# Latent attention in an eight-stage network: which of two DMA queues copies q and which copies k

### What is the reference?

```python
kv_d = lin(x, W_kvD)
q_d = lin(x, W_qD)
k_c, q_c, v = lin(kv_d, W_kU), lin(q_d, W_qU), lin(kv_d, W_vU)
k_r = rope_interleaved(lin(x, W_rk))
q_r = rope_interleaved(lin(q_d, W_rq))
k = concatenate([k_c.reshape(B, T, H, 8), k_r.reshape(B, T, H, 8)], axis=-1)
q = concatenate([q_c.reshape(B, T, H, 8), q_r.reshape(B, T, H, 8)], axis=-1)
scores = einsum('bqhd,bkhd->bhqk', q, k) / sqrt(16)
probs = softmax(where(causal, scores, -inf), axis=-1)
attn = einsum('bhqk,bkhd->bqhd', probs, v.reshape(B, T, H, 16)).reshape(B, T, 256)
return lin(attn, W_o)
```

### Which lines change?

The two loops over the pairs trade engines. SyncE now runs `stage_q`, GpSimd `stage_k`; each keeps the waits that its copies need (q: both parts of a half made, both `q_own` buffers zeroed; k: the first part of a half). `stage_k` and `stage_q` themselves are the same, as are the semaphores that TensorE waits for.

```diff
@@ SyncE
                 nxt.load(sp)
                 for half in range(2):
                     for kind, low in enumerate((nope_low, rope_low)):
-                        sp.wait_ge(low, 2 * half + 1)
-                        stage_k(sp, 0, half_cols(half), first_staged if half == 0 else staged[0], (kind,))
-                stage_k(sp, 1, slice(0, T), staged[1])
+                        sp.wait_ge(low, 2 * half + 2)
+                        if half + kind == 0:
+                            sp.wait_ge(zeroed, 2)
+                        for j in range(PAIR):
+                            stage_q(sp, 0, j, half_cols(half), first_q_staged[j] if half == 0 else q_staged[0], (kind,))
+                stage_q(sp, 1, 0, slice(0, T), second_q_staged)
+                stage_q(sp, 1, 1, slice(0, T), q_staged[1])
                 for p in range(2, PAIRS):
                     sp.wait_ge(scores_made, (p - 1) * PUNITS * QT)
-                    stage_k(sp, p, slice(0, T), staged[p % 2])
+                    stage_q(sp, p, 0, slice(0, T), q_staged[p % 2])
+                    stage_q(sp, p, 1, slice(0, T), q_staged[p % 2])
@@ GpSimd
                 last.then_inc(v_filled, 1)
-                pool.wait_ge(zeroed, 2)
                 for half in range(2):
                     for kind, low in enumerate((nope_low, rope_low)):
-                        pool.wait_ge(low, 2 * half + 2)
-                        for j in range(PAIR):
-                            stage_q(pool, 0, j, half_cols(half), first_q_staged[j] if half == 0 else q_staged[0], (kind,))
-                stage_q(pool, 1, 0, slice(0, T), second_q_staged)
-                stage_q(pool, 1, 1, slice(0, T), q_staged[1])
+                        pool.wait_ge(low, 2 * half + 1)
+                        stage_k(pool, 0, half_cols(half), first_staged if half == 0 else staged[0], (kind,))
+                stage_k(pool, 1, slice(0, T), staged[1])
                 for p in range(2, PAIRS):
                     pool.wait_ge(scores_made, (p - 1) * PUNITS * QT)
-                    stage_q(pool, p, 0, slice(0, T), q_staged[p % 2])
-                    stage_q(pool, p, 1, slice(0, T), q_staged[p % 2])
+                    stage_k(pool, p, slice(0, T), staged[p % 2])
                     if 3 <= p < 7:
                         nxt.scale_up(pool, p - 3)
```

### What does the profiler show before the change?

The page is one execution under the profiler, slowest core; times in us unless marked ns, Lnnn a source line. Parts: engine busy times, 40 slices in busy tenths (PEclk is TensorE's granted clock), DMA queues, the critical chain, the costliest instruction groups (busy, mean ns, idle before and its releaser), DMA issues. The chain is left out here.

```text
span 1550.1 us, 27042 instructions
## 1 busy us (share of the span) xinstructions
PE 1467.6 (95%) x9520; PEld 1224.8 (79%) x9520; DVE 1053.5 (68%) x2019; ACT 863.2 (56%) x1962; POOL 551.9 (36%) x610
## 2 busy tenths in 40 slices
PE   9799989999999999999889999899999999997987
PEld 7678878888988888888556668688888888886976
DVE  3774556675675654444659873688888888887985
ACT  3533345565565533333467745566667666666744
POOL 0145543373343055455677353111011111101580
PEclk9899999999999999999999989999999999999999
DMA  4321101000001373320455330200000000001000
GB/s 162 105 80 55 55 21 56 1 20 20 0 1 43 109 175 94 89 77 27 92 80 74 44 75 1 69 11 22 12 10 20 20 10 10 20 1 45 14 1 27
DMA packets 70053, 71.56 MB, mean 46 GB/s; under 512 B 26104, under 2 KB 59224, under 8 KB 69968
## 3 DMA queue, kind: packets, MB, share of 16 engines
q1 hardware_dynamic: 64416, 64.73, 15.2%
q0 software_dynamic: 4704, 4.40, 2.4%
q10 hardware_dynamic: 848, 1.31, 0.2%
HBM read 59.77 MB, written 1.21 MB: 39 GB/s over the span
## 5 line engine op out<-in xcount | busy, mean ns | idle before, releaser
L2695 ACT ACTIVATE diff_att_probs<-psum,diff_att_neg_max 128x512 f32<-128x512 f32 x256 | 174.4, 696 | 26.6 <-DVE diff_att_neg_max L2765 26.6
L2765 DVE TENSOR_REDUCE diff_att_neg_max<-psum 128x2 f32<-128x1024 f32 x128 | 153.0, 1218 | 25.6 <-PE psum L2585 25.6
L1549 POOL TENSOR_TENSOR gqa_att_probs<-gqa_att_probs,gqa_att_inv_sum 128x128 f32<-128x128 f32 (+3 forms) x128 | 88.3, 722 | 146.9 <-DVE gqa_att_inv_sum L1709 146.9
L2606 PE MATMUL psum<-x_feat,diff_att_mixed_t 128*128 128x128 f32 x1024 | 125.5, 276 | 0.9 <-ACT diff_att_mixed_t L2701 0.8
L2606 PEld LDWEIGHTS psum<-x_feat,diff_att_mixed_t 128*128 128x128 f32 x1024 | 122.3, 193 | 4.6 <-issue 1.9
L585 POOL TENSOR_TENSOR ahead_w_hi<-ahead_w,ahead_zeros 128x512 fp32r<-128x512 f32 x16 | 16.7, 1041 | 272.9 <-DMA ahead_w<-in_L_attn_Wv 272.8
L1161 POOL TENSOR_TENSOR top_scaled<-top_scaled,top_wb 128x512 f32<-128x512 f32 x48 | 65.2, 1366 | 84.6 <-DVE top_scaled L1137 78.2
L1661 ACT ACTIVATE gqa_att_probs<-psum,gqa_att_neg_max 128x128 f32<-128x128 f32 (+3 forms) x128 | 66.5, 525 | 44.4 <-DVE gqa_att_neg_max L1703 44.4
L2777 DVE SCALAR_TENSOR_TENSOR diff_att_mixed<-diff_att_probs,diff_att_ratio 128x512 f32<-128x512 f32 x128 | 87.7, 747 | 1.1
L1137 DVE TENSOR_TENSOR top_scaled<-top_gate,psum 128x512 f32<-128x512 f32 x48 | 32.9, 687 | 77.3 <-PE psum L92 55.4
L1111 ACT ACTIVATE top_gate<-psum 128x512 f32<-128x512 f32 x48 | 28.6, 597 | 101.2 <-PE psum L92 101.2
(11 more groups left out here) (486 smaller groups left out, 4891.9 us busy)
## 6 DMA issues: line engine op xcount, KB each, us to landing
top_wb<-top_w_dram SPq DMA_DIRECT2D x16, 384.0 KB, 4.0
golden_wb<-golden_w_dram SPq DMA_DIRECT2D x8, 512.0 KB, 4.5
top_wb<-top_w_dram SPq DMA_DIRECT2D x16, 256.0 KB, 4.0
mla_att_k_feat<-mla_att_parts SPq DMA_DIRECT2D x56, 64.0 KB, 3.9
mla_att_q_own<-mla_att_parts POOLq DMA_DIRECT2D x112, 32.0 KB, 3.5
ahead_w_nat<-in_L_ffn_w SPq DMA_DIRECT2D x16, 192.0 KB, 3.0
ahead_w_nat<-in_L_ffn_v SPq DMA_DIRECT2D x16, 192.0 KB, 4.8
top_down_w<-in_L_ffn_w SPq DMA_DIRECT2D x1, 3072.0 KB, 11.2
```

What stands on the lines that cost most here:

```text
L1549: last = nc.gpsimd.tensor_tensor(tile, tile, inv_sum[:, s, qt:qt + 1].to_broadcast([P, (qt + 1) * P]), ALU.mult)
L2606: last = nc.tensor.matmul(bank[6][:, qt * P:(qt + 1) * P], mixed_t[:, u % 2, kt, qt * P:(qt + 1) * P], v_tok[:, head, b * QT + kt, :], sta ...
L2695: last = nc.scalar.activation(probs[:, qt, m, :], bank[2 * (qt % 2) + m], ACT.Exp, bias=neg_max[:, qt, m:m + 1], accum_out=row_sum[:, qt, ...
L2765: nc.vector.tensor_reduce(neg_max[:, qt, :], psum[:, 2 * (qt % 2):2 * (qt % 2) + 2, :], AX.X, ALU.max, negate=True).then_inc(maxed, 1)
```

### How fast was the old version?

| what | value |
|---|---|
| time, median of 3 (lowest to highest) | 1552.4 us (1550.39 to 1553.53) |
| the profiled execution's own time | 1551.87 us |
| its span | 1550.1 us |
| granted TensorE clock, mean | 0.982 |
| PE / DVE / ACT / POOL busy | 1467.6 / 1053.5 / 863.2 / 551.9 us |
| GpSimd's queue (q0): packets, MB | 4704, 4.40 |
| SyncE's queue (q1): packets, MB | 64416, 64.73 |
| L1992, the q copies, POOL x144 | 73.1 us busy, mean 516 ns |

### Faster or slower?

The edit cost 0.55% of the run time.

The kernel with the change takes 1560.99 us (median of 7, 1557.0 to 1563.51), the kernel before 1552.71 us beside it (median of 7, 1550.31 to 1556.82): a ratio of 1.0055, 95% interval 1.0039 to 1.0070, so about 8 us slower. The profiled execution took 1562.18 us, with a span of 1560.4 us and a granted clock of 0.978.

A forecast was written before the change was run, and what follows sets the result against it. The prediction took the latent attention to be bounded by TensorE once it runs, and by the staging of q and k before that. 1552.4 + 2.5 (opening) + 2 (later pairs) = 1557 us, range 1548 to 1580.

The forecast's parts named there:

- the opening is bound by the staging of q, and that SyncE makes it later: Opening: a q issue takes 511 ns on GpSimd, a k issue 589 on SyncE; 32 transfers come 2.5 us later.
- the slower landing of SyncE's queue, 2.6 us, eats its earlier start: Opening: SyncE's earlier start (760.94 against 762.15) about cancels against its queue's slower landing, 2.6 us.
- in the later pairs k comes early, q takes its place as the last to arrive, and the wait before pair 2 stays: Later pairs: q arrives last instead of k, and the one wait, 1.86 us at 804.90, stays.
- sixteen q copies take what eight k copies took, with 2 us added over six pairs: Later pairs: stretching goes mainly by bytes, sixteen half-sized transfers take what eight took; 2 us added over six pairs.
- sixteen copies at 1.212 us each might cost 30 us: Later pairs, if stretching goes by the transfer: 23.7 us against 18.7, 5 us a pair, 30 altogether, 1582 us.
- both engines no longer hold each other up: Opening and later pairs: the 1.86 us wait and part of the 3.77 us stand go, 1548 us; faster 0.17.

### Why was the prediction right, and which of its terms were off?

The prediction was 1557 us with slower as the likeliest case (range 1548 to 1580); measured were 1560.99 us against 1552.71, a ratio of 1.0055 (1.0039 to 1.0070). The direction was right, and so was that both the opening and the later pairs lose. The size was not: the forecast added 4.6 us and the change cost 8.3 us, and each of the two terms was little more than half of what the traces show. The main cause has two parts, both on SyncE's queue:

- **The opening, 4.6 us.** TensorE's third group of scores needs all 32 q copies of the first pair. Issued one behind the other they took 16.05 us on GpSimd (762.15 to 778.20) and 22.86 us on SyncE (762.39 to 785.25), 6.8 us more. SyncE began 0.6 us earlier relative to the stage's start, and what it issued was there sooner: the scores followed 1.4 us behind the end of its last issue of these 32, 3.0 us behind GpSimd's. 6.8 - 0.6 - 1.6 = 4.6 us. With the opening alone changed the kernel took 1555.67 us, ratio 1.0028 (1.0011 to 1.0045).
- **Pair 2, 3.6 us.** In the later pairs SyncE's issues of copies are stretched while copies of GpSimd's queue are in flight. With sixteen q copies there, each at least 0.624 us, SyncE ended at 808.60 us; TensorE waited 3.55 us instead of 1.86, and then ran the same 25 matmuls in 5.0 us instead of 3.5, with a granted clock of 0.66 instead of 1.00. With q on SyncE in the six later pairs alone the kernel took 1559.4 us, ratio 1.0055 (1.0035 to 1.0075). With GpSimd's later k copies left out of the change, every q issue of the last four pairs took 624 to 625 ns instead of up to 2912, the wait fell to 1.58 us with the clock full behind it, and the kernel took 1554.18 us, ratio 1.0012 (1.0002 to 1.0022).

Point by point:

**That the opening is bound by the staging of q, and that SyncE makes it later: right, but the term was mis-sized, 2.5 us for 4.6.** It took the price of one q copy from SyncE's k copies, 589 ns against GpSimd's 511. But a q copy has 8 rows and a k copy 16, and SyncE took 625 ns for 8 rows; with q copied in 16-row form the median was 589 ns. The issues also don't stand back to back on SyncE: they start 0.667 us apart, against 0.50 on GpSimd, so the difference is 0.167 us a copy and not 0.078, 5.3 us for 32. Two stretched issues (1.05 and 1.47 us) add most of the rest of the 6.8 us. The Trainium skill, in DMA: Bandwidth & Descriptors, section "Why a DMA increments its semaphore by 16 and not by 1", says that a copy on a hardware queue uses at most 16 engines, as many as divide its outer dimension, and that the issuing sequencer itself writes the rest of the semaphore's 16. An 8-row copy then needs that extra write and a 16-row copy doesn't; the 625 against 589 ns agree in direction, though no run shows the write itself.

**That the slower landing of SyncE's queue, 2.6 us, eats its earlier start: wrong in sign.** The 2.6 us were the median of SyncE's k copies of 32 and 64 KB, while the q copies of the first pair have 16 KB. In the change the landing gave back 1.6 us, as above. That need not be the queue's own speed: before, the DMA engines were busy to a share of 0.66 while TensorE waited for GpSimd's last copies (777.0 to 781.2 us), after to 0.18 (783.0 to 786.7), since GpSimd's copies had ended. The Trainium skill, in DMA: Bandwidth & Descriptors, section "Specifications", has the first byte of a transfer at about 0.6 us from SyncE and about 1 us from GpSimd; the landing times, which are not first bytes, show no such lead: the 32 KB k copies of the first pair landed in 2.3 us in the median from SyncE before and in 2.2 us from GpSimd after.

**That in the later pairs k comes early, q takes its place as the last to arrive, and the wait before pair 2 stays: right.** GpSimd needs 3.8 us for eight k copies, and had issued pair 2's by 796.55 us, SyncE its q copies by 808.60; the wait is for q and grew by 1.7 us.

**That sixteen q copies take what eight k copies took, with 2 us added over six pairs: near for a pair's copies, but the term was too small, 2 us for 3.6, and lay elsewhere.** Sixteen q copies took 12.3 to 15.4 us, where eight k copies had taken 10.4 to 14.3 beside GpSimd's q copies. The stretching does not fall evenly on each copy or each byte of SyncE's: four or five of the sixteen, mostly the fourth to seventh, are longer than 0.7 us, and nearly all the rest take 625 ns. What the runs show is that it goes with GpSimd's copies in flight. That is not all of it. While GpSimd issued the k copies of the first pair, sixteen of 32 KB, none of SyncE's 16 KB q copies from 763.2 to 773.2 us took more than 0.664 us. No run varies the bytes alone, so whether they play a part stays open. The prediction's term also had nothing for the clock, which took 1.5 us of the 3.6. Nor is the loss spread: it stands at pair 2, with 0.73 us of waiting before pair 4 as the only other. From pair 4 on SyncE's sixteen copies take 14.3 to 15.4 us of a period of 14.4 to 14.8, and end just in time, so TensorE sets the pace again. The Trainium skill, in DMA: Bandwidth & Descriptors, section "Issuing engines are not separate DMA queues", says that copies from all issuing engines run on the same 16 DMA engines and interleave; the two runs with GpSimd's later copies left out fit that: SyncE's issues of the last four pairs then stay at 624 to 625 ns in the change, and the median of its k issues fell from 1212 to 589 ns in the kernel before. That section of the Trainium skill also calls the sequencer's time for starting a transfer usually small beside the transfer; here it sets the end: SyncE's issues are 0.667 us apart and 48 of them take 33.9 us.

**That sixteen copies at 1.212 us each might cost 30 us: did not happen,** since the stretched issues aren't so many. **That both engines no longer hold each other up: did not happen either;** it is SyncE that is held, with issues of up to 4.3 us before and 2.9 us after while GpSimd's stay at 0.487 to 0.577 us, and it went on with the roles changed.

A first theory of the measured loss fell too: that SyncE comes to pair 2 late with a backlog of 48 opening copies. With only the later pairs changed there is no backlog, and pair 2 waited 6.5 us, the kernel taking 1559.4 us (ratio 1.0055, 1.0035 to 1.0075). With eight copies of the backlog moved to GpSimd the wait stayed at 3.18 us (1561.74 us): SyncE began on pair 2 2.7 us sooner, at 793.63 us, but its sixteen copies took 15.4 us instead of 12.3, beside GpSimd's k copies. What is open is what in the chip holds SyncE's issue back, a limit on copies under way, the load on the DMA engines or the order in which they serve two queues; no run tells these apart. GpSimd's queue is not the only companion: with none of its copies in flight single issues of 1.22 and 1.81 us fell beside 16 KB loads on an instruction queue, while other such loads stretched nothing. That the parts don't add (3.9 and 7.7 us alone, 8.3 together) is read from the traces: with the opening as before, GpSimd's opening q copies are still in flight, until 791.0 us, when SyncE starts on pair 2 at 785.02 us, and pair 2's sixteen q copies then take 18.9 us.

### What carries over to other kernels?

Where many small copies are staged, price a queue by the distance between the starts of its issues, for copies of the very shape that will stand there, and not by the issues of another shape. Look at what the other queue has in flight when a queue's issues stretch: here SyncE's issues stretched with k on it and with q on it alike, and eight copies moved to an idle GpSimd brought no gain (1561.74 us against 1560.99). A group of copies that ends just ahead of the matmuls costs nothing; one that ends late can be paid twice, as here at pair 2, where 1.7 us more of waiting brought 1.5 us more of matmuls at the lower clock.

### What did the runs show of the hardware that was not expected?

- SyncE's issue of an SBUF-to-SBUF copy took 625 ns in the median for 8 rows and 589 ns for 16, with rows of 2 KB and of 4 KB alike; GpSimd's took 511 ns for 8 rows and 487 for 16.
- Issues on SyncE were slower than on GpSimd for the same 8-row copies (0.667 us apart against 0.50), while what it issued was ready sooner (1.4 us behind the end of the last issue, against 3.0), with the DMA engines less busy meanwhile (a share of 0.18 against 0.66).
- In the later pairs some of SyncE's issues stretch to 1 to 4 us while GpSimd's copies are in flight. They don't always: with the later pairs alone changed, eight 64 KB copies of GpSimd's were in flight from 799.9 to 805.7 us, and of SyncE's issues only one took more than 0.69 us (1.00 us). GpSimd's own stayed at 487 to 577 ns in the kernels before and after, with SyncE's copies in flight.
- Single issues of SyncE's were long without GpSimd's copies, beside a 16 KB load on an instruction queue: one q copy of pair 2 took 1.81 us with GpSimd's later k copies left out of the change, one k copy of pair 5 1.22 us with GpSimd's later q copies left out of the kernel before. Other such loads stretched nothing.
